# Half of attention a's pack copies move from SyncE's queue to ScalarE's queue

## The edit

The half `e = 1` of attention a's pack copies (12 of 24 in each slot) is issued by ScalarE in a new piece of work, `SM`, at the places 18.6, 18.8, 20 and 22, for `j` = 0 to 3. SyncE keeps the half `e = 0` at its old places. Both wait for the same semaphores as before: for `j` = 0 that VectorE has taken the last low part. The 96 counts that TensorE waits for stay the same, as both queues add to one semaphore. Attention b's copies only change their spelling.

```diff
--- before.py
+++ after.py
@@ -81,6 +81,7 @@
     "W": (2.46, 4.59, 4.68, 4.7), "W1": (1.94, 4.22, 4.7, 8.3), "W2": (0, 1.12, 10.38, 15.73),
     "PA": (13.66, 14.37, 17.08, 19.2), "PA1": (13.33, 14.73, 16.32, 18.4), "PA2": (13.25, 14.13, 19.17, 19.19),
     "PB": (122.21, 122.78, 123.24, 123.24), "PB1": (118.2, 118.99, 121.32, 123.69), "PB2": (118.57, 121.21, 121.32, 123.31),
+    "SM": (18.6, 18.8, 20, 22),
     "SL": (17.63, 25.57, 30.38, 34.32),
     "XL": 11.2, "BI": 17.28, "OR": (3.03, 13.42), "OL": (8.48, 16.33),
     "OB": (14.75, 15.17, 15.94, 16.46, 18.29, 18.44, 21.09, 23.11, 28.27, 29.14),
@@ -138,7 +139,7 @@
     for block in PS:
         for kind in ("", "1", "2"):
             puts(block + kind, "T" + kind, block)
-    puts("SL", "SL", "PA")
+    puts("SL", "SL", "PA"), puts("SM", "SM", "PA")
     put(AT["XL"], "XL", 0, "OA"), put(AT["BI"], "BI", 0, "OA")
     for n, block in enumerate(OS):
         put(AT["OR"][n], "OR", 0, block), put(AT["OL"][n], "OL", 0, block)
@@ -469,6 +470,14 @@
 
             return gu_taken, (s.gu("PB") + (3 + n)).at(turn)
 
+        def pack_part(dst, given, j, n, e):
+
+            q, k = Q_PARTS[n], K_PARTS[n]
+            rows = given[2 * DH * j + DH * e:2 * DH * j + DH * e + DH, 0, q, :, :]
+            size, r = KT * S, HB * e + DH * n
+            rows = bass.AP(tensor=rows.tensor, offset=rows.offset, ap=[list(rows.ap[0]), [(2 + k - q) * size, 2], [1, size]])
+            return dst[r:r + DH].rearrange("p q t s -> p q (t s)"), rows
+
         block = ctx.enter_context(nc.Block())
 
 
@@ -510,24 +519,15 @@
                 sp.dma_start(rows, a_fill_in[e]).then_inc(fills_in, 16)
             sp.wait_ge(fills_in, 48)
 
-            def load_pack(dst, given, j, packed):
-
-                for n, (q, k) in enumerate(zip(Q_PARTS, K_PARTS)):
-                    for e in range(2):
-                        rows = given[2 * DH * j + DH * e:2 * DH * j + DH * e + DH, 0, q, :, :]
-                        size = KT * S
-                        rows = bass.AP(tensor=rows.tensor, offset=rows.offset,
-                                       ap=[list(rows.ap[0]), [(2 + k - q) * size, 2], [1, size]])
-                        r = HB * e + DH * n
-                        sp.dma_start(dst[r:r + DH].rearrange("p q t s -> p q (t s)"), rows).then_inc(packed, 16)
-
             def load_a(s, j, turn):
+
                 seq = s.seq["PA"]
                 if j == 0:
                     sp.wait_ge(gu_taken, (s.gu("PA") + 6).at(turn))
                 if seq.some:
                     sp.wait_ge(a_scores, ((seq + -1) * UNITS["A"] + (2 + 4 * (j + 1))).at(turn))
-                load_pack(pack_a[:, j], src_a, j, a_packed[j])
+                for n in range(3):
+                    sp.dma_start(*pack_part(pack_a[:, j], src_a, j, n, 0)).then_inc(a_packed[j], 16)
 
             def load_b(s, block, rotated, j, turn):
                 seq = s.seq[block]
@@ -542,7 +542,10 @@
                     sp.wait_ge(scores, ((seq + -1) * units + units // GROUPS * (j + 3)).at(turn))
                 elif j == 0 and not rotated:
                     sp.wait_ge(wb_split, 1)
-                load_pack(pack_b[:, j % 2, rotated], src_b[:, rotated], j, (u_packed, r_packed)[rotated][j])
+                for n in range(3):
+                    for e in range(2):
+                        sp.dma_start(*pack_part(pack_b[:, j % 2, rotated], src_b[:, rotated], j, n, e))\
+                            .then_inc((u_packed, r_packed)[rotated][j], 16)
 
             def load_maxima(s, turn):
                 sp.wait_ge(ntopT_ready, (s.seq["A"] + 1).at(turn))
@@ -1177,6 +1180,16 @@
                     act.wait_ge(gu_ready, (s.gu(block) + (3 + n)).at(turn))
                     act.activation(src_b[:, 0, n // 2, 0, n % 2, :], gu_bank[n % 2][:, :], ACT.Copy).then_inc(qk_high, 1)
 
+            def load_a(s, j, turn):
+
+                seq = s.seq["PA"]
+                if j == 0:
+                    act.wait_ge(gu_taken, (s.gu("PA") + 6).at(turn))
+                if seq.some:
+                    act.wait_ge(a_scores, ((seq + -1) * UNITS["A"] + (2 + 4 * (j + 1))).at(turn))
+                for n in range(3):
+                    act.dma_start(*pack_part(pack_a[:, j], src_a, j, n, 1)).then_inc(a_packed[j], 16)
+
             def rot_high_step(s, n, turn):
                 seq = s.seq["RB"]
                 if n == 0 and seq.some:
@@ -1208,6 +1221,8 @@
                         half_tanh(s, block, n, turn)
                     elif kind == "T1":
                         qk_step(s, block, n, turn)
+                    elif kind == "SM":
+                        load_a(s, n, turn)
                     elif kind == "W2":
                         rot_high_step(s, n, turn)
```

## What the kernel has to compute

```python
def _L0_attn_a_ref(x, Wq, bq, Wk, bk, Wv, bv, Wo, bo):
    ...
    q = proj(Wq, bq)
    k = proj(Wk, bk)
    v = proj(Wv, bv)
    scores = jnp.einsum('bhsd,bhtd->bhst', q, k) * SCALE
    mask = _block_mask(S)
    scores = jnp.where(mask[None, None], scores, -jnp.inf)
    attn = jax.nn.softmax(scores, axis=-1)
    out = jnp.einsum('bhst,bhtd->bhsd', attn, v)
    ...
def _L0_attn_b_ref(x, Wqkv, Wout, bout):
    ...
    num = jnp.exp(jnp.einsum('bhqd,bhkd->bhqk', q_rot, k_rot) * scale)
    den = jnp.sum(jnp.exp(jnp.einsum('bhqd,bhkd->bhqk', q, k) * scale), axis=-1, keepdims=True)
    ...
x = x + _L0_attn_a_ref(_layernorm(x, axis=-1), ...)
x = x + _L0_ffn_ref(_layernorm(x, axis=-1), ...)
x = x + _L0_attn_b_ref(_layernorm(x, axis=-1), ...)
x = x + _L0_ffn_ref(_layernorm(x, axis=-1), ...)
```

## Where the time went without the edit

| what | value |
|---|---|
| time, median of 3 runs (lowest to highest) | 2593.28 us (2589.51 to 2595.23) |
| the profiled execution: its own time, its span | 2595.68 us, 2593.9 us |
| busy share of TensorE, VectorE, ScalarE, GpSimd | 81%, 54%, 56%, 31% |
| the chain that ended last: TensorE, issue, VectorE, ScalarE, DMA | 51%, 19%, 9%, 9%, 5% |
| DMA issues into `pack_a` from `src_a` | 384 of 64.0 KB, all from SyncE, 2.3 us from issue to landing |
| DMA issues into `pack_b` from `src_b` | 768 of 64.0 KB, all from SyncE, 2.5 us from issue to landing |

### Its profile

The page is one execution under the profiler, slowest core; times in us unless marked ns, Lnnn a source line. Parts: engine busy times, 40 slices in busy tenths (PEclk is TensorE's granted clock), DMA queues, the critical chain, the costliest instruction groups (busy, mean ns, idle before and its releaser), DMA issues.

```text
span 2593.9 us, 70330 instructions
## 1 busy us (share of the span) xinstructions
PE 2095.5 (81%) x25221; PEld 1439.7 (56%) x25221; DVE 1402.5 (54%) x2972; ACT 1448.9 (56%) x3580; POOL 814.4 (31%) x1131
## 2 busy tenths in 40 slices
PE   3567888889797888979798797979889797978775
PEld 2355455656564665656465565646556574645444
DVE  3355446564655657465565646556474655645433
ACT  1214656657475655747565674756567475755572
POOL 0013133333333323243323333332333333333321
PEclk7668789989898999989899998989999898988887
DMA  4222324151432415143241414234242423323121
GB/s 144 49 70 69 76 74 86 55 120 51 104 71 79 88 59 111 51 108 67 85 85 61 106 51 112 67 88 83 67 94 62 103 69 96 73 76 70 55 57 37
DMA packets 129727, 202.82 MB, mean 78 GB/s; under 512 B 26768, under 2 KB 60560, under 8 KB 129312
## 3 DMA queue, kind: packets, MB, share of 16 engines
q1 hardware_dynamic: 129344, 197.80, 31.8%
HBM read 67.87 MB, written 51.52 MB: 46 GB/s over the span
## 4 chain that ended last, share of the span: by engine, by line
PE 51%; issue 19%; DVE 9%; ACT 9%; DMA 5%; POOL 4%; SPq 2%; ACTq 1%; DVEq 0%; POOLq 0%
PE gu_bank L1007 15%; PE d_bank L1023 7%; ACT s_bank L1134 5%; PE o_bank L939 5%; PE s_bank L902 3%; PE gu_bank L982 3%; PE gu_bank L1035 3%; PE s_bank L889 3%; PE s_bank L769 3%; PE s_bank L923 2%; DMA xn<-o_scr_B 2%; PE s_bank L882 2%; ACT probs_B L1124 2%; PE s_bank L777 2%; SPq L522 1%
## 5 line engine op out<-in xcount | busy, mean ns | idle before, releaser
L1134 ACT ACTIVATE s_bank<-s_bank 128x512 f32<-128x512 f32 x1024 | 605.2, 592 | 217.5 <-PE s_bank L902 216.8
L1555 POOL TENSOR_TENSOR h<-tmp,h 128x512 fp32r<-128x512 f32 x192 | 246.4, 1284 | 622.9 <-DVE h L1419 620.2
L1124 ACT ACTIVATE probs_B<-s_bank 128x512 f32<-128x512 f32 x640 | 341.7, 601 | 170.4 <-PE s_bank L923 160.7
L1401 DVE SCALAR_TENSOR_TENSOR tmp<-tmp,gu_bank 128x512 f32<-128x512 f32 x192 | 131.6, 686 | 361.6 <-ACT tmp L1163 361.6
L1572 POOL TENSOR_SCALAR_AFFINE_SELECT probs_B<-probs_B 128x256 f32<-128x256 f32 x512 | 200.8, 422 | 199.1 <-ACT probs_B L1124 199.1
L902 PE MATMUL s_bank<-pack_b 48*128 48x512 f16 x1024 | 206.4, 409 | 55.5 <-ACT s_bank L1134 41.3
L1007 PE MATMUL gu_bank<-xT,w_g 128*128 128x256 f32 x1536 | 238.0, 294 | 8.1 <-DVE tmp L1401 4.1
L1023 PE MATMUL d_bank<-w_d,h 128*128 128x256 f32 x1536 | 230.9, 292 | 6.4 <-POOL h L1555 6.0
L1007 PE MATMUL gu_bank<-xT,w_u 128*128 128x256 f32 x1536 | 234.2, 291 | 0.4 <-DVE tmp L1407 0.4
L1007 PEld LDWEIGHTS gu_bank<-xT,w_g 128*128 128x128 f32 x1536 | 197.2, 189 | 41.4 <-issue 17.0
L1023 PEld LDWEIGHTS d_bank<-w_d,h 128*128 128x128 f32 x1536 | 194.2, 188 | 43.1 <-issue 30.6
(11 more groups left out here) (144 smaller groups left out, 3491.1 us busy)
## 6 DMA issues: line engine op xcount, KB each, us to landing
pack_b<-src_b SPq DMA_DIRECT2D x768, 64.0 KB, 2.5
pack_a<-src_a SPq DMA_DIRECT2D x384, 64.0 KB, 2.3
x<-in_L_attn_a_x_dram SPq DMA_DIRECT2D x32, 512.0 KB, 4.2
o_scr_A<-o_raw SPq DMA_DIRECT2D x64, 256.0 KB, 2.0
o_scr_B<-o_raw SPq DMA_DIRECT2D x64, 256.0 KB, 2.7
rden_on<-r_scr_A SPq DMA_DIRECT2D x32, 256.0 KB
xn<-o_scr_A SPq DMA_DIRECT2D x32, 256.0 KB
x_scr<-x SPq DMA_DIRECT2D x16, 512.0 KB, 2.6
```

Of the source, the lines that this page charges most:

```text
L1124: act.activation(probs["B"][:, n % RING, :], score_bank(s, "N", n // 2, n % 2)[:, :], ACT.Exp, scale=SM_SCALE)\
L1134: act.activation(bank[:, :], bank[:, :], ACT.Exp, scale=SM_SCALE, accum_out=den[:, 0, j, 2 * tile + e, t:t + 1]).then_inc(den_exp, 1)
L1555: pool.tensor_tensor(h[1][:, i % 2, :], tmp[:, i % 2, :], h[0][:, i % 2, :].bitcast(F32), ALU.subtract)\
```

## A guess before measuring

TensorE was taken to bound the kernel, standing still for ScalarE where the change acts. About 3 us lost per slot, a third caught up, left 2 us in 16 slots, 32 us: 2625 us, 8 in 10 between 2588 and 2668 us.

## Measured

The edit cost 2.7% of the run time.

The kernel takes 2662.33 us (median of 3 runs, 2659.01 to 2664.54) instead of 2593.28 us: 1.0266 times as long, 95% interval 1.0246 to 1.0286. The profiled execution has a span of 2660.6 us, 66.7 us more than before.

A forecast was written before the change was run, and what follows sets the result against it.

The forecast's parts named there:

- what becomes of the delay: Over 16 slots: TensorE's gaps catch up a third of about 3 us, leaving 2 us per slot, 32 us.
- the two queues hindering each other: While SyncE issues its six copies into pack_b: if both queues hinder each other, the loss is more; no size given.
- The order of the work: On ScalarE behind the last high part: wait and issues use up 7.22 us idle; a later exponential pair begins 3.9 us later.
- The price of an issue: On ScalarE's queue: an issue was assumed to take as long as on SyncE, 595 ns.
- The delay of TensorE: TensorE's next piece, at 1306.15 us, already waits for the late exponentials: about 3 us lost per slot.
- Copies that nobody waits for: Attention a's pack copies, from 1302.09 us: would land 2 to 4 us earlier, which nothing waits for.
- The way to the other side: ScalarE's issue costs say 0.1 us, idle time swallows wait and issues: 2585 us; faster overall was given 0.17.

## Afterwards

### Why the prediction was wrong

The prediction was slower, 2625 us, in a range up to 2668 us. The kernel took 2662.33 us: the right way, but a loss of 69 us where 32 us were forecast. The step that failed is the last one, what becomes of the delay: 2 us per slot were put down, and 5.4 us per turn were lost. A term that was named but put at nothing, the two queues hindering each other, is part of it.

**The main cause of the outcome** is that TensorE stands still longer ahead of attention a's first scores, which begin 13.1 instead of 9.2 us after VectorE's last low part (the last piece of attention a's queries and keys), and that its clock falls behind this stop. The change makes two things late at once. First, ScalarE, in its fixed order, waits for the low part and then issues copies where it used to work through the exponentials of attention b's denominators, whose banks TensorE needs back; the last of eight pairs of them ends 12.5 us after the low part instead of 9.0. With the wait and nine small computations in place of the issues, and no copy on ScalarE's queue, the kernel took 2642.56 us; with the wait alone it took 2593.63 us, as before. Second, SyncE's six copies of attention b's rotated queries and keys, issued at the same moment as ScalarE's, land 12.1 us after the low part instead of 6.8.

ScalarE's lateness alone is enough for most of the loss: with the change and these rotated copies issued some 4 us earlier, so that TensorE never waited for them, the kernel took 2655.68 us, 52.8 us above the kernel before with the same move. How much would stay with ScalarE in time and the copies on two queues, no run shows.

**The order of the work: right.** The prediction said that the wait comes behind the last high part and that the 7.22 us of idle time are used up by wait and issues together. The seventh pair of exponentials was forecast 3.9 us late and was 4.2 us late (9.97 instead of 5.81 us after the low part in one turn). That the forecast came so near is partly luck: ScalarE's first six issues took 1.4 us longer than forecast, and the six further ones, forecast at 3.6 us, ran beside exponentials and in two waits for TensorE, of 1.21 and 0.96 us. A reading was off, without harm to the sum: the four exponentials that ScalarE did in the meantime follow each other after 0.60 us (1293.04, 1293.64, 1294.24 and 1294.84 us), not 0.79.

**The price of an issue: near enough.** It was set at 595 ns, what one took SyncE. ScalarE's issues took 630 ns in the median; the first six, beside six of SyncE's, took 5.01 us or 0.84 us each. Some of the later ones ran while ScalarE computed: an issue began at 1329.42 us inside an exponential that began at 1329.18 us and ran 0.58 us.

**The delay of TensorE: a little small.** About 3 us per slot were forecast; the first scores of attention a came 3.9 us later (13.1 instead of 9.2 us, medians).

**What becomes of it: wrong.** The prediction let a third be caught up in TensorE's gaps, and put down 2 us per slot. In place of it the delay grew, to 5.4 us for each of the loop's twelve turns (155.4 instead of 150.0 us). After the longer stop of TensorE (2.48 us in the turn read, 1.24 us before) its granted clock was 0.50 to 0.55 in the next 10 us, for nearly all of them the lower of its two levels (1.2 instead of 2.4 GHz), where it had been 1.00; the 24 matmuls with `wa_o` took 5.20 us instead of 3.14 us; and the transposes behind them began 24.99 us after the low part instead of 19.13 us. The twelve turns lost 65.1 us in this way and the end 6.7 us; 5.1 us had been gained ahead of them.

**Copies that nobody waits for: half right.** It was said that attention a's pack copies would land earlier and that nothing waits for them. The second part holds in the full turns. In the first slot, with little other work, TensorE did wait for them:

```profile
PE s_bank L769 <- DMA pack_a<-src_a: 10.4, 4, 2.9
PE s_bank L772 <- DMA pack_a<-src_a: 3.7, 4, 1.6
```

The first line is the kernel before (68 to 150 us), the second the changed kernel (68.1 to 140.5 us): 10.4 us in four waits became 3.7 us in four. The second and third sequences start 8.2 and 9.1 us earlier, of which 5.1 us are left at the fourth.

**The two queues hindering each other: named, not priced.** The prediction said that it is more if the queues hinder each other. They do: SyncE's six rotated copies into `pack_b` came 5.3 us later, and in six of the change's twelve turns TensorE's stop is put down to them (20.8 us in all over the span; before, 9.7 us, none of it in these turns). In three of the twelve the first scores came more than 1 us after ScalarE was through. With 12 copies of constant data issued by ScalarE and no wait, this alone brought the kernel to 2662.43 us, with more bytes to move than the change has; with the wait and only three of the real copies per slot on ScalarE, which then was not late for its issues, the kernel took 2619.06 us. In the change these copies are nearly as late as ScalarE; with them out of the way the loss was 52.8 us instead of 69.

The Trainium skill, "Trainium Kernel Development and Optimization", section Key Constraints, says that copies from several queues run on the same 16 DMA engines and interleave, so that a further issuing engine saves only the sequencer's issue time. The trace agrees: the rotated copies stayed on SyncE's queue and still came late, while the copies into `pack_a` landed 4.3 and 5.3 us after their issue instead of 2.3.

**The way to the other side** was an issue of 0.1 us on ScalarE. Its issues took 0.63 us, so that case did not come.

### What to carry to other kernels

An engine that computes in a fixed order pays for an issue twice, with the issue itself and with the wait that stands in front of it; each may fit into its idle time alone, so add both up and compare the sum with the idle time at that place, not with the engine's busy share (56% here). With the wait alone, or with the wait and three issues in the turns in which TensorE was not slow, ScalarE was in time; with the wait and twelve issues it was 3.5 us late. Look also at whose copies the new ones will meet, even where no byte is added: copies that came hardly in time land late, here 5.3 us later. And price a delay of TensorE with what its clock does afterwards: with ScalarE 1.6 us late and nothing else changed on the queues, a turn lost 3.4 us.

### What the hardware showed that I had not expected

A delay of 1.6 us became a loss of 3.4 us per turn, with TensorE's clock at the lower of its two levels behind it. In the kernel before, a stop of TensorE of 1.24 us ahead of the first scores left the granted clock at 1.00; with ScalarE kept busy by nine small computations there were stops of 1.34 and 0.89 us in a row, the clock was 0.50 for the next 5 us, and 24 matmuls took 5.04 us instead of 3.14 us. The length of the stop does not settle it: in one of the twelve turns of the change, behind a stop of 3.82 us, the clock was 0.52 for 2.6 us, 0.77 for the next 2.0 us and 1.00 after that, and the same 24 matmuls took 3.14 us.

Two queues issued at the same time undisturbed in the first slot, where little else is transferred. In the changed kernel ScalarE issued 12 copies in 7.85 us (0.65 us each) while SyncE issued nine in 6.24 us (0.69 us each); in the kernel before SyncE, alone, issued 18 in 12.63 us (0.70 us each). These are the lines from the timelines, the first of the kernel before:

```profile
68.98 12.63 SPq L522 DMA_DIRECT2D pack_a<-src_a  x18
...
68.09 6.24 SPq L530 DMA_DIRECT2D pack_a<-src_a  x9
...
68.10 7.85 ACTq L1191 DMA_DIRECT2D pack_a<-src_a  x12
```

The Trainium skill, "Perfetto Trace Analysis", section DMA Instruction — HWDGE (DVE, Sync), shows one descriptor generator, shared by two sequencers, that an issue locks for exclusive use. If an issue held it from its start to its end, the 21 issues would take turns; here they ran side by side, and SyncE's took as long as alone. So by the trace no issue held it for its whole length; whether the two queues have one each or take turns within an issue, no run shows. In a full turn, with other transfers under way, six issues of ScalarE took 5.01 us and six of SyncE's beside them 5.53 us, where SyncE's six alone had taken 4.73 us before.
